# Adaptive-norm block with linear-cost attention and mixture of experts: small operations of the head on other engines and in another order

### What is the reference?

```python
# B, S, D = 2, 512, 256; lin(x, W, b) = x @ W.T + b; scale = 1 / sqrt(D)
mod = (silu(c) @ wmod).reshape(2, 6, 1, D)
sa, ca, ga, sb, cb, gb = (mod[:, i] for i in range(6))
ga = (2 * (ga >= 0) - 1) * maximum(abs(ga), 0.25)      # the same for gb
h = layernorm(x) * (1 + ca) + sa
# attention, on h = layernorm(h) * ln_g + ln_b
query, keys, values = lin(h, Wq, bq), lin(h, Wk, bk), lin(h, Wv, bv)
qw = exp(lin(query, Wqa, bqa) * scale);       qw = qw / cumsum(qw, axis=1)
mixed_keys = cumsum(qw * query, axis=1) * keys
kw = exp(lin(mixed_keys, Wka, bka) * scale);  kw = kw / cumsum(kw, axis=1)
x = x + ga * (cumsum(kw * mixed_keys, axis=1) * values)
h = layernorm(x) * (1 + cb) + sb
# 16 experts (176 wide, the best 6 of each token, weighted) and a shared one (352 wide)
x = x + gb * moe(h)
```

### Which lines change?

The scaled attention biases (vecs) and the bias of the values (bvga) are computed on GpSimd. The gate of ga is worked out in PSUM without a copy first. The modulation of sb, cb and gb is computed behind (0, x1) instead of behind (0, k1); ScalarE copies it out, adding the one of cb, and the gate of gb is worked out at the end of batch 0's steps. For the first feature half of batch 0, the mixing of keys and of values (and the addition to x) is done on GpSimd. In HEAD, v0 and v1 of batch 0 stand ahead of ka0 and ka1, and batch 1 has q, v, qa all ahead of (0, x0). ScalarE takes k0 of batch 0 out to SBUF. GpSimd weights the first query half ahead of the low parts of z, and splits batch 1's q ahead of weighting the last half of the keys.

```diff
 HEAD = [(0, n) for n in ("z0", "z1", "q0", "q1", "qa0", "qa1", "k0", "k1")]
-HEAD += [(1, n) for n in ("z0", "z1", "k0", "k1")] + [(0, n) for n in ("ka0", "ka1", "v0", "v1")]
-HEAD += [(1, n) for n in ("v0", "v1", "q0", "q1")] + [(0, n) for n in ("x0", "x1")]
-HEAD += [(1, "qa0"), (1, "qa1"), (0, "n0"), (0, "n1"), (0, "router")]
-STAYS = [(0, n) for n in ("k0", "k1", "x0", "x1")]
+HEAD += [(1, n) for n in ("z0", "z1", "k0", "k1")] + [(0, n) for n in ("v0", "v1", "ka0", "ka1")]
+HEAD += [(1, n) for n in ("q0", "q1", "v0", "v1", "qa0", "qa1")] + [(0, n) for n in ("x0", "x1", "n0", "n1", "router")]
+STAYS = [(0, n) for n in ("k1", "x0", "x1")]
 HEAD_BANK = {(0, "z"): 6, (0, "q"): 0, (0, "qa"): 6, (0, "k"): 2, (1, "z"): 4, (1, "k"): 4, (0, "ka"): 6, (0, "v"): 0,
...
 NTH = {g: n + 1 for n, g in enumerate(GROUPS)}
-OUT = {g: n + 1 for n, g in enumerate(g for g in GROUPS if g not in STAYS)}
+TAKEN = [g for g in GROUPS if g not in STAYS and g not in ((0, "v0"), (0, "v1"))]
+FIRST = TAKEN.index((1, "q0"))
+TAKEN[FIRST:FIRST] = [(0, "v0"), (0, "v1")]
+OUT = {g: n + 1 for n, g in enumerate(TAKEN)}
...
+            def mix_first_keys():
...
+                pool.wait_ge(pooled, 1)
+                pool.wait_ge(group_out, OUT[0, "k0"])
+                pool.tensor_tensor(qkv[0][:, 1, 0, :], qkv[0][:, 1, 0, :], qkv[0][:, 0, 0, :],
+                                   ALU.mult).then_inc(mk_ready[0], 1)
...
+            def mix_first_values(c):
...
+                v, x = qkv[0][:, 0, 0, c], xT[:, 0, c]
+                mark(pool.tensor_tensor(v, v, qkv[0][:, 1, 0, c], ALU.mult))
+                settle()
+                pool.tensor_tensor(x, x, v, ALU.add).then_inc(x1_first, 1)
...
             def split_mixed():
-                pool.wait_ge(mk_full, 1)
+                pool.wait_ge(mkh_ready, 1)
                 pool.tensor_tensor(mxl[:, 0, :], qkv[0][:, 1, 0, :], mxh[:, 0, :], ALU.subtract).then_inc(mk_split[0], 1)
...
             inverse_std(0, 1, of_batch[0])
+            pool.wait_ge(vec_in, 16)
+            pool.tensor_scalar(vecs[:], vec[:, VEC["bqa"]:VEC["bka"] + 1:2, :], QK_SCALE, None,
+                               ALU.mult).then_inc(vecs_ready, 1)
             inverse_std(1, 1, of_batch[0])
...
                 proj_low(PROJ[name])
+            pool.wait_ge(ga_taken, 1)
+            pool.wait_ge(biases_ready, 1)
+            pool.tensor_tensor(bvga[:], modT[:, MOD_T["ga"], :, :],
+                               vec[:, VEC["bv"], :].unsqueeze(2).broadcast_to([P, KD, B]),
+                               ALU.mult).then_inc(bvga_ready, 1)
             for m in range(KD):
                 query_product(0, m)
+            weigh(1, 0, 0)
             for k in range(KD):
                 split_z(k)
-            for m in range(KD):
-                weigh(m + 1, 0, m)
+            weigh(2, 0, 1)
+            mix_first_keys()
+            split_mixed()
             weight_low(0, 0)
-            split_mixed()
+            for m in range(KD):
+                key_product(0, m)
             weight_low(1, 1)
-            for m in range(KD):
-                key_product(0, m)
             weigh(3, 1, 0)
+            for m in range(KD):
+                split_q(1, m)
             for c in HALF:
                 weigh(4, 1, 1, c)
-            for m in range(KD):
-                split_q(1, m)
+            pool.wait_ge(pooled, 3)
+            pool.wait_ge(group_out, OUT[0, "v0"])
+            pool.wait_ge(xT_in, 16)
+            for c in HALF:
+                mix_first_values(c)
             inverse_std(2, 1, slice(0, NT // 2))
...
-            released = {(1, "k0"): (group_out, OUT[1, "z0"]), (1, "k1"): (group_out, OUT[1, "z1"]),
-                        (0, "v0"): (mod_taken, 1), (0, "v1"): (group_out, OUT[0, "q1"]),
-                        (1, "v0"): (group_out, OUT[1, "k0"]), (1, "v1"): (group_out, OUT[1, "k1"]),
-                        (1, "q0"): (group_out, OUT[1, "v0"]), (1, "q1"): (group_out, OUT[1, "v1"]),
-                        (0, "x0"): (mk_full, 2), (1, "qa0"): (group_out, OUT[1, "q1"])}
+            released = {(1, "z0"): (ga_taken, 1), (1, "z1"): (ga_taken, 1),
+                        (1, "k0"): (group_out, OUT[1, "z0"]), (1, "k1"): (group_out, OUT[1, "z1"]),
+                        (0, "v0"): (group_out, OUT[0, "q0"]), (0, "v1"): (group_out, OUT[0, "q1"]),
+                        (1, "q0"): (group_out, OUT[1, "k0"]), (1, "q1"): (group_out, OUT[1, "k1"]),
+                        (1, "v0"): (group_out, OUT[1, "q0"]), (1, "v1"): (group_out, OUT[1, "q1"]),
+                        (1, "qa0"): (group_out, OUT[1, "v0"]), (1, "qa1"): (group_out, OUT[1, "v1"]),
+                        (0, "x0"): (mk_full, 1)}
...
-                    pe.wait_ge(x1_ready, 5 if b else 2 + m)
+                    pe.wait_ge(x1_ready, 2 * KD if b else m + 1)
+                    if b == 0:
+                        pe.wait_ge(x1_first, m + 1)
                     for k in range(KD):
...
                 group(*g)
-                if g == (0, "k1"):
-                    pe.wait_ge(group_out, OUT[0, "q0"])
+                if g == (0, "x1"):
                     modulation(["sb", "cb", "gb"], wmod_in, bank[0])
...
             up_u(3, 3, 0)
-            pe.wait_ge(mod_ready, 1)
             down(0, 0, True, False)
...
                 elif kind == "k":
-                    act.wait_ge(awl_ready, len(PROJ))
+                    if b:
+                        act.wait_ge(awl_ready, len(PROJ))
                     act.wait_ge(turned_done, 1)
...
-                    out = qkv[b][:, 2, m, :] if b else src[:]
+                    act.wait_ge(bvga_ready, 1)
+                    out = qkv[b][:, 2, m, :] if b else src[:] if m else qkv[0][:, 0, 0, :]
                     ins = act.activation(out, src[:], ACT.Identity,
...
             def mixed_high(b, m):
...
                 act.wait_ge(mk_ready[m], b + 1)
-                src = qkv[b][:, 1, m, :] if b else bank[HEAD_BANK[0, "k"] + m][:]
+                src = bank[HEAD_BANK[0, "k"] + m][:] if (b, m) == (0, 1) else qkv[b][:, 1, m, :]
                 act.activation(mxh[:, m, :], src, ACT.Copy).then_inc(mkh_ready, 1)
-                if b == 0:
-                    if m:
-                        act.wait_ge(mk_split[m], 1)
+                if (b, m) == (0, 1):
+                    act.wait_ge(mk_split[m], 1)
                     act.activation(qkv[0][:, 1, m, :], src, ACT.Copy).then_inc(mk_full, 1)
...
+            def take_modulation():
...
+                act.wait_ge(mod_done, 2)
+                for i, name in enumerate(("sb", "cb", "gb")):
+                    act.activation(modT[:, MOD_T[name]].rearrange("p k b -> p (k b)"),
+                                   bank[0][:, i * KD * B:(i + 1) * KD * B], ACT.Copy,
+                                   bias=1.0 if name == "cb" else 0.0).then_inc(mod_taken, 1)
+                act.wait_ge(mod_taken, 2)
...
                 out_of(0, f"q{m}")
-            proj_high(PROJ["ka"])
             act.wait_ge(vecs_ready, 1)
             out_of(0, "qa0")
+            proj_high(PROJ["ka"])
             normalize(1, range(NT))
             out_of(0, "qa1")
+            out_of(0, "k0")
             for k in range(KD):
...
                 mixed_high(0, m)
-            for g in HEAD[HEAD.index((0, "ka0")):]:
+            for g in TAKEN[TAKEN.index((0, "ka0")):TAKEN.index((0, "cT"))]:
+                if g == (1, "qa0"):
+                    act.wait_ge(inverted, 2 * KD)
                 if g == (0, "n0"):
-                    act.wait_ge(mod_ready, 1)
-                if g not in STAYS:
-                    out_of(*g)
+                    take_modulation()
+                out_of(*g)
             route_exp(0)
...
                 if c.start:
-                    settle()
-                mark(dve.tensor_tensor_scan(qkv[0][:, x, m, c], run[:, m, c], idle[:, c], before, ALU.add, ALU.bypass))
-                settle()
+                    dve.wait_ge(pooled, nth - 1)
+                dve.tensor_tensor_scan(qkv[0][:, x, m, c], run[:, m, c], idle[:, c], before,
+                                       ALU.add, ALU.bypass).then_inc(pooled, 1)
...
             def mix_with_keys(m):
...
+                dve.wait_ge(pooled, KD)
                 k = group_bank(0, f"k{m}")[:]
...
-            def mix_with_values(m, c=slice(0, S)):
+            def mix_with_values(m, nth, c):
...
                 dve.wait_ge(group_out, OUT[0, f"v{m}"])
+                dve.wait_ge(pooled, nth)
                 mark(dve.tensor_tensor(v, qkv[0][:, 1, m, c], v, ALU.mult))
...
             def split_h(b):
...
                     dve.wait_ge(h2_split, KD * B)
+                    dve.wait_ge(mod_taken, 2)
                     take_out(b, "n0", modT[:, MOD_T["cb"], 0, b:b + 1], modT[:, MOD_T["sb"], 0, b:b + 1])
...
-            def take_modulation(names, src):
-                j = MOD_T[names[0]]
-                mark(dve.tensor_copy(modT[:, j:j + len(names)].rearrange("p j k b -> p (j k b)"), src))
```

(90 more changed lines are left out.)

### What did one profiled run look like?

How to read it: one execution, slowest core, us unless ns; L and a number is a source line. 1 busy time by engine, 2 the same in 40 slices (tenths; PEclk the granted TensorE clock), 3 DMA queues, 4 the chain that set the end, 5 groups by cost and what they waited for, 6 DMA issues and landing times.

```text
span 295.5 us, 3761 instructions
## 1 busy us (share of the span) xinstructions
PE 271.7 (92%) x1180; PEld 218.8 (74%) x1180; DVE 203.2 (69%) x345; ACT 144.9 (49%) x231; POOL 132.4 (45%) x98
## 2 busy tenths in 40 slices
PE   3999969399698999999899999999999999999994
PEld 2887748277586777888687788887888888888883
DVE  2988989964887998889867586545545545445552
ACT  4547555414542458933552748544454444554420
POOL 1467685541443354655346243444434444334400
PEclk9979679959899999999999999999999999999998
DMA  7950011000216445265545344337555455445201
GB/s 211 391 236 2 0 54 53 0 2 1 75 57 192 154 119 175 89 183 174 152 125 175 93 172 144 110 98 241 175 162 138 153 172 177 154 149 191 57 3 71
DMA packets 18354, 37.53 MB, mean 127 GB/s; under 512 B 2945, under 2 KB 4737, under 8 KB 18209
## 3 DMA queue, kind: packets, MB, share of 16 engines
q1 hardware_dynamic: 17424, 35.95, 39.0%
q10 hardware_dynamic: 912, 1.38, 1.4%
HBM read 36.20 MB, written 1.11 MB: 126 GB/s over the span
## 4 chain that ended last, share of the span: by engine, by line
PE 58%; DVE 18%; issue 7%; POOL 5%; DMA 5%; ACT 3%; SPq 1%; DVEq 0%; ACTq 0%; POOLq 0%
PE bank L396 17%; PE bank L397 17%; PE bank L405 17%; POOL wl L300 3%; DMA cwide<-crows 3%; PE bank L418 2%; DVE run L906 2%; DVE bank L1081 2%; DVE qkv L958 2%; DMA wmod<-in_wmod 2%; PE bank L433 1%; DVE act_l L1093 1%; DVE run L949 1%; DVE qkv L917 1%; DVE xT L1103 1%
## 5 line engine op out<-in xcount | busy, mean ns | idle before, releaser
L300 POOL TENSOR_TENSOR wl<-stage,wh 128x768 fp32r<-128x768 f32 x50 | 95.2, 1905 | 116.6 <-ACT wh L630 116.6
L396 PE MATMUL bank<-hh,wh 128*128 128x512 f32 x200 | 79.9, 400 | 4.4 <-POOL wl L300 3.8
L397 PE MATMUL bank<-hh,wl 128*128 128x512 f32 x200 | 78.5, 392 | 0.0
L734 ACT ACTIVATE act_h<-bank 128x512 fp32r<-128x512 f32 x50 | 30.0, 599 | 83.1 <-DVE bank L1086 76.5
L405 PE MATMUL bank<-hl,wh 128*128 128x512 f32 x196 | 61.0, 393 | 0.0
L1081 DVE TENSOR_TENSOR bank<-bank,cwide 128x512 f32<-128x512 f32 x44 | 30.7, 697 | 36.0 <-PE bank L405 31.4
L1093 DVE TENSOR_TENSOR act_l<-bank,act_h 128x512 fp32r<-128x512 f32 x50 | 34.2, 684 | 24.0 <-ACT act_h L734 23.8
L396 PEld LDWEIGHTS bank<-hh,wh 128*128 128x128 f32 x200 | 38.0, 190 | 14.1 <-POOL wl L300 5.3
L397 PEld LDWEIGHTS bank<-hh,wl 128*128 128x128 f32 x200 | 38.0, 190 | 7.6
L405 PEld LDWEIGHTS bank<-hl,wh 128*128 128x128 f32 x196 | 37.1, 189 | 7.9
L630 ACT ACTIVATE wh<-stage 128x768 fp32r<-128x768 f32 x50 | 42.1, 842 | 0.0
(11 more groups left out here) (141 smaller groups left out, 302.3 us busy)
## 6 DMA issues: line engine op xcount, KB each, us to landing
stage<-in_tiles SPq DMA_DIRECT2D x50, 384.0 KB, 3.4
cwide<-crows SPq DMA_DIRECT2D x40, 128.0 KB, 3.5
cwide<-crows SPq DMA_DIRECT2D x8, 224.0 KB, 3.4
cwide<-crows SPq DMA_DIRECT2D x8, 192.0 KB, 3.4
qkv<-in_aw SPq DMA_DIRECT2D x5, 256.0 KB, 5.7
cwide<-crows SPq DMA_DIRECT2D x8, 160.0 KB, 3.3
xT<-in_xT SPq DMA_DIRECT2D x1, 1024.0 KB, 10.1
outT<-xT ACTq DMA_DIRECT2D x4, 256.0 KB, 2.9
```

The source lines that it names most:

```text
L300: pool.tensor_tensor(wl[:, r % RING, :], stage[:, r % STAGE, 0:WCOLS], wh[:, r % RING, 0:WCOLS], ALU.subtract).then_inc(wl_ready, 1)
L396: pe.matmul(out, wts_h[k], x_h[k], start=first and k == 0, stop=False)
L397: pe.matmul(out, wts_l[k], x_h[k], start=False, stop=False)
L734: act.activation(act_h[:, r % 3, :], u_ps[r % len(u_ps)][:], ACT.Copy).then_inc(acth_ready, 1)
```

### What were the times without the change?

| | before |
|---|---|
| three runs, us | 295.54, 297.60, 297.88 (median 297.60) |
| profiled execution, its own time, us | 297.43 |
| its span in the profile, us | 295.5 |
| busy share of the span: TensorE, VectorE, ScalarE, GpSimd | 92%, 69%, 49%, 45% |
| VectorE busy in 20:30, 30:40, 40:50, 50:60 us (of 10.00 each) | 8.95, 9.67, 9.04, 9.55 |
| TensorE busy in the same stretches | 9.52, 8.53, 8.76, 5.17 |
| TensorE's granted clock in the same stretches (share of full) | 0.96, 0.66, 0.83, 0.92 |
| TensorE busy in 100:120, 150:200, 200:250 us | 18.90, 49.54, 49.93 |

### What was expected?

One dependent chain, mostly through VectorE, was taken to bound the first 60 us, with TensorE the limit behind it. Gains of 1.3, 2.0 and 1.4 us (4.7), plus 1 and less GpSimd costs, made about 5.5: 292.1 us, range 289.0 to 295.3.

### What happened to the run time?

Change in run time: -0.92%.

The changed kernel takes 0.9908 of the time of the kernel before (95% interval 0.9886 to 0.9931). The medians of 21 runs each are 293.82 and 296.42 us, so the change gains about 2.7 us (0.0092 of 296.42). The forecast was a gain of 5.5 us. The median lies in the range that was forecast (289.0 to 295.3 us), but a change of less than 1% had been given a chance of 0.16 only. In a second comparison, on one chip, the same two kernels stood at 0.9941 (0.9896 to 0.9986).

A forecast was written before the change was run, and what follows sets the result against it.

The forecast's parts named there:

- That the head's length passes to the end nearly whole: First 60 us: TensorE limits behind the head, so time saved there reaches the end nearly whole, unless DMA or routing takes it.
- The first exponential, sized at 1.3 us: Head, query weights: biases on GpSimd and no copy bring the running sum from 28.21 to about 26.9, 1.3 us.
- The sum of the key weights at 41.9 us: Head, batch 0 keys: cb's one and gb's gate leave VectorE, key products start sooner; sum from 45.22 to 41.9, another 2.0 us.
- The first half of the values on GpSimd, 1.4 us: Value mixing: its first half, 0.70 and 0.69 us of VectorE, goes to GpSimd, gaining 1.4 us.
- Batch 1's weight products done ahead, another 1 us: Behind the x transposes: second-batch weight products are done ahead of the modulation, giving another 1 us there.
- The modulation hidden behind the second normalisation: Behind the x transposes: 2.95 us of TensorE modulation moves where TensorE waits for the second normalisation anyway.
- its way to the slower side: GpSimd late at value products, x transposes wait, TensorE's clock falls, n0 delayed: about 299 us; slower by over 1%, chance 0.04.
- The sum: Whole kernel: all terms together gain about 5.5 us, giving 292.1 us.
- the GpSimd product on the path: First mixed keys: a GpSimd product of 1.28 us on the path, against 0.76 us on VectorE.
- first term: Head: the running sum behind the first exponential starts 1.3 us earlier, at about 26.9 instead of 28.21.
- second one: Head: the sum of the key weights starts at 41.9, gaining another 2.0 us.
- last one: Behind the x transposes: second-batch weight products done ahead of the modulation give another 1 us.

### Why was the prediction right in direction and twice too large?

The main cause of the measured outcome, as far as the traces show it: the change makes the dependent chain of the head 3 us shorter up to the x transposes of batch 0 (x0, then x1; they start at 55.70 us instead of 58.62), and takes batch 1's query weights out of the way of the second normalised input (n0), which is worth 2 us more; but the modulation, moved behind the x transposes, runs there at TensorE's lower clock level and takes these 2 us and 0.6 more. It took 5.12 us, not 2.95. From the x transposes to n0's high part the kernel before takes 7.9 us, the changed one 8.5, and the changed one without the modulation 6.0. With nine idle products in the two gaps ahead of it, and nothing else changed, the modulation took 2.88 us, that stretch 6.0, and the kernel went from 0.9908 to 0.9805 of the kernel before (0.9772 to 0.9838), a gain of 5.8 us (0.0195 of 296.84), where the changed kernel gains 2.7.

Point by point:

- *That the head's length passes to the end nearly whole* held within 1.4 us. From the moment when the expert weights of batch 0 are taken out to the end of the span there were 211.5 us before (295.5 less 84.03) and 211.8 in the changed kernel (294.4 less 82.60), and 210.1 to 212.4 in five variants of the changed kernel. So the profiled executions differ by 1.1 us in span; the medians, 2.6 us apart, differ by more than this pair does.
- *The first exponential, sized at 1.3 us,* was more: it starts at 24.85 us instead of 27.49. With the biases alone put back on VectorE it started 1.2 us later, so the biases are that size, and the missing term is the gate. Its last operation, on 128x4 values, took 1.27 us in the kernel before and 0.16 after, when one of its operands lay in PSUM. The bias products on 128x2 values took 1.29 us for two. In the kernel before both lie beside a large GpSimd subtraction, as the timeline of all engines of that kernel shows:

```profile
24.69 1.30 POOL L320 TENSOR_TENSOR awl<-sg,awh 128x512 fp32r<-128x512 f32 x1 [0.27 <-ACT sg L639]
24.74 1.27 DVE L1137 SCALAR_TENSOR_TENSOR modT<-gate_sign,gate_size 128x4 f32<-128x4 f32 x1
...
25.95 1.29 POOL L320 TENSOR_TENSOR awl<-qkv,awh 128x512 fp32r<-128x512 f32 x1
```

  The bias products ran from 26.04 to 27.33, beside the second of these. The tiny operations end 0.02 and 0.09 us behind GpSimd's. In the changed kernel the same gate operation runs inside such a subtraction and is not held (the same view of the changed kernel):

```profile
24.43 1.29 POOL L324 TENSOR_TENSOR awl<-sg,awh 128x512 fp32r<-128x512 f32 x1
24.58 0.16 DVE L1183 SCALAR_TENSOR_TENSOR modT<-gate_sign,bank 128x4 f32<-128x4 f32 x1
```

  The Trainium skill, "SBUF — State Buffer", section "SBUF: two separate sides", says that VectorE and GpSimd share one pair of SBUF ports as an exclusive lock, taken among others by a VectorE operation with two SBUF inputs, and held for the whole instruction. The 1.27 us with both inputs in SBUF and the 0.16 us with one in PSUM agree with it.
- *The sum of the key weights at 41.9 us,* 3.3 us earlier in all, failed as a size: it came at 43.42, 1.8 us earlier. The work that left VectorE there had cost little, for in the kernel before the exponential that the sum needs only ended at 44.98, 0.24 us ahead of it. The pooled first half starts 3.0 us earlier (34.56 against 37.57), but the high part of the mixed keys only 1.5 (38.83 against 40.30), as ScalarE first takes out the keys of batch 1 and a weight tile (37.52 to 38.93), and TensorE is at the value products until 41.1. That the value products in front are not the whole of it is shown: with the keys in front of them again, the exponential came only 0.17 us earlier (both counted from the end of the first statistics of batch 1), with the key products at the lower clock. With the modulation computed early, as in the kernel before, the value products ran at the full clock and the exponential came 0.57 us earlier. How much is ScalarE's order was not tried by itself.
- *The first half of the values on GpSimd, 1.4 us,* held nearly: the lead over the kernel before grows from 1.8 us at the key weights to 2.9 at the x transposes, 1.1 us. Now TensorE waits there for GpSimd, not VectorE.
- *Batch 1's weight products done ahead, another 1 us,* was too small: without the modulation the stretch from the x transposes to n0's high part shrinks by 2.0 us (7.9 to 6.0).
- *The modulation hidden behind the second normalisation:* this step failed, and it is the one that costs most. It was priced by a row at the full clock, and the wait that was to hide it was taken for granted. In the kernel before n0's data was complete at 64.53 us and TensorE, at the lower level on batch 1's query weights, took it up at 65.76. In the changed kernel the data was complete at 61.52 and n0 began at 63.06, behind the modulation: from x1 on the granted clock was at the lower level (x1's four transposes 1.09 us, x0's 0.63). The lead fell from 2.9 us at x0 to 2.3 at n0's high part. Another 0.9 went behind n0, where the first expert products met the lower level (2.78 us from the first of them to the routing products, 1.90 before), so that 1.4 were left at the expert weights. Without the modulation n0's high part began 3.15 us earlier, and in its old place 3.2 us, of which 2.6 lie behind x0. The prediction had named a fallen clock as its way to the slower side, with GpSimd's lateness as the reason; TensorE did wait 1.81 and 0.86 us for GpSimd's part of x, less than the 4.54 us that it had waited for VectorE before, and it cost about half of the gain instead of all.
- *The sum* was partly luck. Its parts give 4.7 less 0.5 for the GpSimd product on the path plus 1, that is 5.2 us and not 5.5; and the 4.8 us by which n0's high part leads with the gaps filled are made of a larger first term (2.6 for 1.3), a second one that did not come, and a larger last one (2.0 for 1).

The Trainium skill, "TensorE: Matmul & The Clock Gate", section "What's actually happening", says that the array's clock has two levels only, half and full, set by how busy TensorE has been recently, and that the same kernel can meet the change at other places from run to run. The trace agrees: 128x512 products one right behind the other took 0.39 us in one stretch and 0.63 in another, and with the same 1.8 and 0.86 us gaps x1's transposes took 0.63 us in the kernel without the modulation and 1.09 in the changed one.

What stays open: how often the changed kernel's clock falls there, and so how much of the missing 2.8 us of the median it is. Both of its traces have it (5.12 us each), and so has the one with the biases back. But the mean granted clocks of the two traced executions, 0.959 and 0.964, belong to the lower 12 of the 31 that were timed (0.956 to 0.966); the other 19 stand at 0.968 to 0.977, and none of those was traced. Apart from four above 298 us, the lower ones took 293.9 to 296.5 us (median 295.2) and the higher ones 291.2 to 296.9 (median 293.3). If the fall ahead of the modulation is what sets the lower ones apart, which is not shown, it costs about 2 us where it comes, and the filled kernel (0.969 to 0.980, median 291.1) has a gain beyond it that no trace here explains. The mean clock alone does not set the time: in the kernel before, beside the changed one on one chip, executions at 0.957 to 0.964 and at 0.968 to 0.971 took the same (medians 296.3 and 296.5). The kernel with the modulation early has n0 as early as any, but measured 0.9882, where the changed kernel stood at 0.9941 on the same chip and at 0.9908 in the first comparison; the intervals overlap. The gaps filled is the only one whose time alone is clear of the changed kernel's.

### What carries over to other kernels?

Price a block of small TensorE work by the clock it will meet in its new place, not the one it has in the old row: look at what stands idle in front of it. And look whether the wait that is to hide it is there: in the kernel before there was none at n0, and what was waited in front of x0 (4.54 us) was followed by the lower level already. Nine idle products in the gaps gave back more (0.9908 to 0.9805) than the 1.5 us that n0 visibly waited. A tiny VectorE operation that takes as long as the large GpSimd one beside it, and ends just behind it, is waiting and not working: put one operand in PSUM or the operation on another engine.

### What did the runs show of the hardware?

The 24 tiny products on their own weights take 2.74 to 2.95 us at the full clock and 5.12 at the lower level, a factor of 1.8. Waits of 1.81 and 0.86 us with 0.63 us of work between them preceded the lower level at x1 in the changed kernel, though not in the kernel without the modulation nor in the one with it early, where nearly the same waits (1.80 and 1.78, then 0.86) left x1 at the full level and the level fell a little later. Nine further products of 0.23 us each in those gaps kept the full level until the modulation was nearly through (granted clock 0.90 in 58 to 60 us, 0.50 in 60 to 62; the eight transposes behind it took 2.04 us, partly waiting for data).
